# Space feed-forward: turning back and adding each batch's output one batch later

### Which function is being tuned?

```python
x = x + y
h2 = _rmsnorm(x, g2)
ffn = jnp.einsum('btf,df->btd', jax.nn.silu(jnp.einsum('btd,fd->btf', h2, W_ffn1) + b_ffn1), W_ffn2) + b_ffn2
return x + ffn
```

### What does the change do?

The turn back of batch b is issued behind the hidden products of batch b+1 and ahead of the `turn_in` of batch b+2; its completion has a semaphore of its own. VectorE's add of batch b stands behind the norm of batch b+2 and the skip add of batch b+1. The skip adds have a semaphore of their own too. The first and the last batch are written out around a loop over the six between.

```diff
@@ -2372,16 +2372,17 @@
         xt_ps, n_ps, f_ps = sc.ps("xt_ps", [P, NT, P]), sc.ps("n_ps", [P, NT, D]), sc.ps("f_ps", [P, S])
         h_ps = [sc.ps(f"h{c}", [P, S]) for c in range(CH)]
         DN, DX = Steps(sc.sem("dve_norm"), rms_steps("x")), Steps(sc.sem("dve_xt"), "xt")
-        DV = Steps(sc.sem("dve"), "skip add")
+        DS, DV = Steps(sc.sem("dve_skip"), "skip"), Steps(sc.sem("dve"), "add")
         PX = Steps(sc.sem("pe_xt"), "xt")
-        PE = Steps(sc.sem("pe"), " ".join(f"h{c}" for c in range(CH)) + " f turn", ahead=2)
+        PE = Steps(sc.sem("pe"), " ".join(f"h{c}" for c in range(CH)) + " f", ahead=2)
+        PT = Steps(sc.sem("pe_turn"), "turn")
         AC = Steps(sc.sem("act"), " ".join(f"hid{c}" for c in range(CH)) + " ft")
         PO = Steps(sc.sem("pool"), "x_rstd")
         with nc.Block() as block:
 
             @block.vector
             def _(dve):
-                for s in (DN, DX, DV):
+                for s in (DN, DX, DS, DV):
                     s.lead(dve)
 
                 def norm(b):
@@ -2395,24 +2396,32 @@
                     dve.tensor_scalar(xt[i][:, :], xt_ps[:, :, :].rearrange("p t c -> p (t c)"), PACK_S.of(wt, "g2"),
                                       None, ALU.mult).then_inc(*DX("xt"))
 
-                def batch(b, i, more):
-                    hb, xb = h[:, bass.ds(b * NT, NT), :], x[:, bass.ds(b * NT, NT), :]
-                    if more:
-                        norm(b + 1)
-                    dve.tensor_tensor(xb, xb, hb, ALU.add).then_inc(*DV("skip"))
-                    if more:
-                        turned(b + 1, 1 - i)
-                    dve.wait_ge(DV.sem, DV.at(b, "skip"))
-                    dve.wait_ge(PE.sem, PE.at(b, "turn"))
+                def skip(b):
+                    xb = x[:, bass.ds(b * NT, NT), :]
+                    dve.tensor_tensor(xb, xb, h[:, bass.ds(b * NT, NT), :], ALU.add).then_inc(*DS("skip"))
+
+                def add(b):
+                    xb = x[:, bass.ds(b * NT, NT), :]
+                    dve.wait_ge(DS.sem, DS.at(b, "skip"))
+                    dve.wait_ge(PT.sem, PT.at(b, "turn"))
                     dve.tensor_tensor(xb, xb, n_ps[:, :, :], ALU.add).then_inc(*DV("add"))
+
+                def batch(b, i, late):
+                    norm(b + 1)
+                    skip(b)
+                    if late:
+                        add(b - 1)
+                    turned(b + 1, 1 - i)
 
                 norm(0)
                 turned(0, 0)
+                batch(0, 0, False)
                 with nc.vector.Fori(0, B // 2 - 1) as pair:
                     for i in range(2):
-                        batch(2 * pair + i, i, True)
-                batch(B - 2, 0, True)
-                batch(B - 1, 1, False)
+                        batch(2 * pair + i + 1, 1 - i, True)
+                skip(B - 1)
+                add(B - 2)
+                add(B - 1)
 
             @block.gpsimd
             def _(pool):
@@ -2424,6 +2433,7 @@
             def _(pe):
                 PX.lead(pe)
                 PE.lead(pe)
+                PT.lead(pe)
 
                 def turn_in(b):
                     pe.wait_ge(DN.sem, DN.at(b, "x_out"))
@@ -2432,32 +2442,45 @@
                         mm = pe.transpose(xt_ps[:, t, :], xn[:, t, :], PACK_S.of(wt, "ident"))
                     mm.then_inc(*PX("xt"))
 
-                def batch(b, i, more):
+                def hidden(b, i):
                     pe.wait_ge(DX.sem, DX.at(b, "xt"))
                     for c in range(CH):
                         pe.wait_ge(AC.sem, AC.at(b - 1, f"hid{c}"))
                         pe.matmul(h_ps[c][:, :], PACK_S.of(wt, "w_ffn1")[:, c * P:(c + 1) * P], xt[i][:, :],
                                   start=True, stop=True).then_inc(*PE(f"h{c}"))
-                    if more:
-                        turn_in(b + 1)
+
+                def out(b):
                     pe.wait_ge(AC.sem, AC.at(b - 1, "ft"))
                     for c in range(CH):
                         pe.wait_ge(AC.sem, AC.at(b, f"hid{c}"))
                         mm = pe.matmul(f_ps[:, :], PACK_S.of(wt, "w_ffn2")[:, c * D:(c + 1) * D], hid[c][:, :],
                                        start=(c == 0), stop=(c == CH - 1))
                     mm.then_inc(*PE("f"))
+
+                def turn_out(b):
                     pe.wait_ge(AC.sem, AC.at(b, "ft"))
                     pe.wait_ge(DV.sem, DV.at(b - 1, "add"))
                     for t in range(NT):
                         mm = pe.transpose(n_ps[:, t, :], ft[:, t * P:(t + 1) * P], PACK_S.of(wt, "ident"))
-                    mm.then_inc(*PE("turn"))
+                    mm.then_inc(*PT("turn"))
+
+                def batch(b, i):
+                    hidden(b, i)
+                    turn_out(b - 1)
+                    turn_in(b + 1)
+                    out(b)
 
                 turn_in(0)
+                hidden(0, 0)
+                turn_in(1)
+                out(0)
                 with nc.tensor.Fori(0, B // 2 - 1) as pair:
                     for i in range(2):
-                        batch(2 * pair + i, i, True)
-                batch(B - 2, 0, True)
-                batch(B - 1, 1, False)
+                        batch(2 * pair + i + 1, 1 - i)
+                hidden(B - 1, 1)
+                turn_out(B - 2)
+                out(B - 1)
+                turn_out(B - 1)
 
             @block.scalar
             def _(act):
@@ -2469,7 +2492,7 @@
                         act.activation(hid[c][:, :], h_ps[c][:, :], ACT.Silu, bias=PACK_S.of(wt, "b_ffn1")[:, c:c + 1])\
                            .then_inc(*AC(f"hid{c}"))
                     act.wait_ge(PE.sem, PE.at(b, "f"))
-                    act.wait_ge(PE.sem, PE.at(b - 1, "turn"))
+                    act.wait_ge(PT.sem, PT.at(b - 1, "turn"))
                     act.activation(ft[:, :], f_ps[:, :], ACT.Identity, bias=PACK_S.of(wt, "b_ffn2")).then_inc(*AC("ft"))
```

### What does the profiler show before the change?

One profiled execution on the slowest core, in us unless ns is written; L12 is line 12 of the kernel. 1 busy time (PEld: TensorE's weight loads), 2 busy tenths in 40 slices (PEclk: granted clock), 3 DMA queues, 4 the chain that ended last, 5 costly groups with the idle time before them and its releaser, 6 DMA issues. The chain is left out here.

```text
span 2885.7 us, 44190 instructions
## 1 busy us (share of the span) xinstructions
PE 1978.1 (69%) x10732; PEld 674.0 (23%) x10732; DVE 2045.7 (71%) x4222; ACT 1281.0 (44%) x1571; POOL 911.7 (32%) x1072
## 2 busy tenths in 40 slices
PE   4479999998667888861316766666676588887622
PEld 2112222211232222241201111111132222222321
DVE  6637777778576787757266888989935677776671
ACT  5778999995433454500014333333123335554000
POOL 2210000000132333310227888888811313332102
PEclk7789999999777999955657777777688789998555
DMA  4332111111142111120300000000001411110203
GB/s 150 90 92 62 57 53 56 56 38 32 48 113 56 46 47 42 36 91 0 106 0 0 1 0 0 0 0 0 0 0 44 130 40 46 46 47 30 87 0 106
DMA packets 131987, 133.56 MB, mean 46 GB/s; under 512 B 18240, under 2 KB 120768, under 8 KB 131648
## 3 DMA queue, kind: packets, MB, share of 16 engines
q1 hardware_dynamic: 130624, 129.95, 15.4%
q0 software_dynamic: 1280, 2.62, 0.3%
HBM read 68.80 MB, written 57.02 MB: 44 GB/s over the span
## 5 line engine op out<-in xcount | busy, mean ns | idle before, releaser
L606 ACT ACTIVATE h_pr<-h_s 128x1024 f32<-128x1024 f32 x512 | 498.0, 1022 | 97.5 <-PE h_s L645 86.2
L945 ACT ACTIVATE layer_attn_pr<-layer_attn_s 128x1024 f32<-128x1024 f32 (+2 forms) x384 | 327.7, 882 | 335.1 <-PE layer_attn_s L995 334.8
L699 DVE TENSOR_REDUCE h_top<-h_m 128x1 f32<-128x512 f32 x512 | 333.7, 681 | 104.7 <-PE h_m L622 103.8
L2317 POOL TENSOR_TENSOR all_v<-ss_st,ss_c_sb 128x512 f32<-128x512 f32 x256 | 328.7, 1296 | 75.3 <-DVE ss_st L2254 71.5
L930 POOL TENSOR_SCALAR_AFFINE_SELECT layer_attn_pr<-layer_attn_pr 128x256 f32<-128x256 f32 (+1 forms) x384 | 185.5, 483 | 497.2 <-ACT layer_attn_pr L945 497.0
L967 PE MATMUL layer_attn_m<-layer_attn_ks,layer_attn_qs 64*128 64x128 bf16 (+3 forms) x1024 | 278.4, 315 | 50.0 <-DVE layer_attn_top L1075 37.6
L1075 DVE CUSTOM_DVE_ANT_0 layer_attn_masked_m<-layer_attn_m,layer_attn_ramp 128x384 bf16<-128x384 f32 (+1 forms) x512 | 303.2, 614 | 13.2 <-PE layer_attn_m L967 6.1
L2254 DVE TENSOR_TENSOR_SCAN ss_st<-ss_decay,ss_u 128x512 f32<-128x512 f32 x256 | 310.0, 1211 | 0.0
L658 PE MATMUL h_o<-h_pr,h_vq 128*32 128x512 f32 x2048 | 274.5, 608 | 0.5 <-ACT h_pr L606 0.5
L645 PE MATMUL h_s<-h_qs,h_ks 64*128 64x512 bf16 x1024 | 222.9, 386 | 6.9 <-ACT h_pr L606 5.6
L1071 DVE TENSOR_REDUCE layer_attn_top<-layer_attn_m 128x2 f32<-128x256 f32 (+1 forms) x256 | 142.9, 560 | 104.0 <-PE layer_attn_m L971 98.9
(11 more groups left out here) (349 smaller groups left out, 3185.1 us busy)
## 6 DMA issues: line engine op xcount, KB each, us to landing
layer_attn_qs<-stack_q SPq DMA_DIRECT2D x128, 98.0 KB
h_ks<-stack_k SPq DMA_DIRECT2D x128, 96.0 KB
stack_q<-heads_layer_q_part SPq DMA_DIRECT2D x96, 128.0 KB, 2.3
stack_k<-heads_layer_k_part SPq DMA_DIRECT2D x96, 128.0 KB, 2.3
layer_attn_ks<-stack_k SPq DMA_DIRECT2D x128, 96.0 KB
expert_planes<-layer_experts_in_zeros SPq DMA_DIRECT2D x16, 512.0 KB, 2.9
h_qs<-stack_q SPq DMA_DIRECT2D x64, 98.0 KB
stack_q<-heads_h_q_part SPq DMA_DIRECT2D x48, 128.0 KB, 2.3
```

What stands on the lines that cost most here:

```text
L606: act.activation(pr[2 * (p % 2) + p2][:, :, :], s_ps[p2][:, :, :], ACT.Exp, scale=1.0)\
L699: dve.tensor_reduce(top[g % 2][:, j % 2, j // 2, qt:qt + 1], m_ps[(g + n) % 2][:, :], AX.X, ALU.max, negate=True).then_inc(m_read, 1)
L945: act.activation(pr_of(g, u)[:, :, 0:w], s_ps[u % 2][:, :, 0:w], ACT.Exp, scale=SCALE)\
L2317: pool.tensor_tensor(hc[j % HC], st[j % STATES][:, :], c_sb[f][:, :], ALU.mult)\
```

### How fast was the old version?

| what | value |
|---|---|
| time, median of three | 2891.19 us (2886.99 to 2901.08) |
| the profiled execution's own time | 2887.43 us |
| its span | 2885.7 us |
| TensorE's mean granted clock in it | 0.809 of full speed |
| first hidden product of the stage starts | 2109.2 us |
| last add of the stage starts | 2188.53 us |
| stretch 2120 to 2172 us (52.00 us): TensorE, VectorE, ScalarE, GpSimd busy | 43.70, 22.57, 18.40, 5.03 us |
| granted clock in that stretch | 1.00 |
| stretch 2109.2 to 2120 us: TensorE busy, granted clock | 10.50 us, 0.72 |

### What was predicted before the run?

TensorE was taken to bound the stage, with two waits per batch. Gains of 11.4 us over six batches and 1.6 us at the first, less 0.5 us and possible loop costs, left about 12.5 us: 2878 us, between 2870 and 2887.

### What happened to the run time?

The edit saved 0.50% of the run time.

| what | before | after |
|---|---|---|
| time, median of eight runs each | 2895.26 us (2886.99 to 2902.00) | 2880.68 us (2872.84 to 2884.87) |
| ratio, with its 95% interval | | 0.9950 (0.9933 to 0.9968) |
| the profiled execution's own time | 2887.43 us | 2877.67 us |
| its span | 2885.7 us | 2876.0 us |
| start of the first hidden product | 2109.22 us | 2111.43 us |

The kernel became faster by 14.6 us in the medians, half a per cent; by the interval the gain lies between 9 and 19 us. The stage alone, read from the two traces, became shorter by 14.65 us.

A forecast was written before the change was run, and what follows sets the result against it.

The forecast's parts named there:

- TensorE's two waits: In every batch TensorE stands 0.69 us behind the hidden products and 0.93 us behind the output products.
- The root of the norm's wait: VectorE's next norm follows the output add, so the 0.69 us wait stems from the 0.93 us wait for ScalarE's copy.
- input copied some 2.5 us earlier: At the turn back, ScalarE's copy is done some 2.5 us ahead, under the next hidden products.
- VectorE's chain for a batch: Norm 3.4 us, skip add, output add and copy at 0.7 to 0.75 us each, about 6 us together.
- The time of a batch: On TensorE without waits, two sets of products at 3.44 us and two turns at 0.50 us: 7.9 us, from 9.79.
- The first batch: At the start of the stage, its turn back leaves the path, a gain of 1.6 us.
- The last batch: At the end of the stage, a turn comes between its products, a loss of 0.5 us.
- The 0.2 us that some passes of the loop might cost: In the loop over the middle batches, some turns may cost 0.2 us each.
- a gain within half a per cent: For the whole kernel, a result within 0.5% had chance 0.54, against 0.42 for faster by over 0.5%.
- a fall of the clock under denser matmuls: TensorE at its lower clock for half the stage, four batches 7.9 us more each, net 19 us slower; slower had 0.04.

### Why was the prediction right, and which of its terms were off?

**The main cause of the gain is that TensorE's two waits of every batch are gone.** From one set of hidden products to the next, a batch of the stage took 9.79 us before and 7.74 us after. In the steady part of the stage TensorE had stood idle for 11.1 us of 72.84 us; after the change it is 0.9 us of 59.34 us. The two waits themselves were 0.69 and 0.93 us a batch, 1.62 of the 2.05 us gained. Most of the rest is what a wait costs beside its idle time. The eight matmuls of a set of products are recorded with 3.60 us, but in a stream the next group starts 3.44 us behind their start, so each wait also ends an overlap of 0.16 us; and each of the two turns, begun behind a wait, took 0.05 to 0.06 us longer to the next start than in a stream. The whole stage became shorter by 14.65 us, 13.5 us without the 1.15 us that its first eight matmuls gained from an earlier rise of the clock. The whole kernel went from 2895.26 to 2880.68 us, ratio 0.9950 (0.9933 to 0.9968).

**Which engine sets the pace.** The prediction said that TensorE bounds the stage, and that it waits behind the hidden products for the norm and behind the output products for ScalarE's copy. Both hold, and both orders had to change to take the waits away. With VectorE's order changed alone, a batch took 8.81 us: the wait for the norm was gone, the one for the copy stayed at 0.78 us. With TensorE's order changed alone, a batch took 13.69 us and the kernel 2912.97 us, ratio 1.0080 (1.0053 to 1.0106): the add, still ahead of the norm, then hung on the late turn back and held the norm up with it. VectorE's order alone brings 0.98 us a batch. TensorE's brings another 1.07 us, but only on top of it. These shares are read from the traces; the whole kernel's medians, 2884.80 us with VectorE's order alone and 2880.68 us with both, lie only 4.1 us apart and were taken in different sets of runs.

**The root of the norm's wait.** The prediction said that the norm's wait has its root in the wait for ScalarE's copy, by way of the add that stands ahead of the norm. Its second half holds, its first does not. In the kernel before, this add and the end of the norm were

```profile
2121.35 0.69 DVE L2407 TENSOR_TENSOR all_x<-all_x,sf_n_ps 128x512 f32 x1 [4.17 <-PE sf_n_ps L2452]
...
2124.68 0.69 DVE L139 SCALAR_TENSOR_TENSOR sf_xn<-all_h,sf_st 128x512 f32<-128x512 f32 x1 [1.12 <-POOL sf_st L153]
```

The add starts 0.20 us behind the next hidden products (2121.15 us), and from its start to the end of the norm go 4.02 us, longer than the 3.60 us of these products, however long TensorE had waited ahead of both. And with VectorE's order changed alone the norm's wait was gone, although TensorE still waited 0.78 us for the copy. So the root is the add's place ahead of the norm. That kernel also has the new semaphores and the first batch written out, but the one with TensorE's order changed alone has them too and became slower; they are not what takes the wait away.

**Slack under the new order.** Forecast was that the turn back would find its input copied some 2.5 us earlier. ScalarE's copy now ends at 2129.26 us and the turn back starts at 2131.80 us, 2.5 us later. The normed input is ready 2.7 us ahead of its turn. VectorE's chain for a batch was put at about 6 us, though its terms (3.4 + 0.7 + 0.7 + 0.75 us) add up to 5.6 us. It is 7.61 us from one copy of the turned input to the next, less 2.32 us of waiting for the turn back, so 5.3 us, of which 1.12 us is the wait for GpSimd within the norm. Both are well inside the batch.

**The time of a batch.** Forecast was 7.9 us from 3.44 us for each set of products and 0.50 us for each turn. The products took that. The turns took 0.44 us: the 0.50 us had been read from turns that TensorE began after a wait, and here they stand in a stream. The gain was so put at 1.9 us a batch where 2.05 us were measured, at 11.4 us where six batches gave 12.3 us.

The Trainium skill, "TensorE: Matmul & The Clock Gate", section "Step-by-step: what each phase is for", says that matmuls stay in program order and that only weight loads are pulled ahead of matmuls under way. The traces agree. After the change the weight load of the first turn back starts at 2123.63 us, 0.43 us ahead of its own matmul at 2124.06 us and under the last hidden product:

```profile
2123.63 0.14 PEld L2464 LDWEIGHTS sf_n_ps<-space_wt_s,sf_ft 128*128 128x128 f32 x1 [0.24 <-issue]
```

In the kernel before, the first two Silu outputs of a batch were written by 2123.75 us, and still the output products that read them started only at 2125.93 us, behind the turn in that waited until 2125.43 us:

```profile
2122.30 1.45 ACT L2469 ACTIVATE sf_hid<-sf_h,space_wt_s 128x512 f32<-128x512 f32 x2 [1.78 <-PE sf_h L2439]
```

So TensorE can't step over a turn that waits, and the order in which it is given its work had to be changed by hand.

**The ends.** The first batch was to gain 1.6 us. The distance to the second set of hidden products went from 11.93 to 9.19 us, 2.74 us, of which 1.15 us is the earlier rise of the clock, which is luck, and 1.59 us the change. The last batch was to lose 0.5 us for the turn now between its products. From its hidden products to the last add it went from 8.66 to 9.01 us, 0.35 us: the turn costs 0.44 us, and the last wait for ScalarE fell by 0.08 us. The 0.2 us that some passes of the loop might cost didn't come at all: TensorE has no gap at any of them.

**The sum.** 12.3 + 1.6 - 0.35 is 13.5 us of the change's own, where 11.4 + 1.6 - 0.5 = 12.5 us were forecast. Of the 1.0 us between them 0.9 us lies in the six batches, nearly all of it the price of a turn (0.44 for 0.50 us, twelve times), and 0.15 us in the last batch. The 0.2 us for a pass of the loop was named but had no share in the 12.5 us. The gain between the medians is 14.6 us with an interval of 9 to 19 us, which can't tell 12.5 from 13.5 us; the traces do. That the forecast time of 2878 us came so near the 2880.68 us measured is in part luck: it was reckoned from 2891.19 us, and the median of before rose to 2895.26 us. The forecast also took a gain within half a per cent for likelier than a larger one, and the measured 0.50% lies on that border. Run four times over, the stages together were 56.6 us shorter in the medians and 52.1 us in the profiled spans, 13 to 14 us a pass; from pass to pass, with the first products taken off, it was 13.50, 13.58 and 13.48 us. The single profiled spans differ by only 9.7 us, since the layers ahead of the stage and behind it, which the change doesn't touch, came out 2.2 and 2.7 us longer. Over six profiles the part behind the stage lies between 695.85 and 700.77 us, and with the stage run four times it is 696.3 us before and 696.1 us after. So nothing of the gain is given back behind the stage.

**The way it could have been slower.** The prediction named a fall of the clock under denser matmuls, for 2910 us. It didn't happen: the granted clock was 1.00 over the 59.34 us behind the first products. The clock fell by the opposite way, with TensorE's order changed alone, behind gaps of 4.2 to 4.3 us. There the turn in and the output products took 5.46 us where the kernel before needs 0.50 + 3.44 = 3.94 us at the full clock; the granted clock was 0.71, between the levels of 1.2 and 2.4 GHz. The waits of 0.7 to 0.9 us before the change had not brought it down.

### What carries over to other kernels?

Where the bounding engine ends each step with a small operation that waits for another engine's copy of what it has just made, issue that operation behind the next step's first products, and count what the copy then has in slack. Before moving it, follow who waits for its result: each engine takes its work in order, so the consumer must be moved behind whatever the bounding engine needs next, or the later result holds that up and can cost more than the wait did. Take the price of a small operation from a place where it stands in a stream, and when the gain is near the spread of the total, repeat the stage in both kernels and compare those.

### What did the runs show of the hardware that had not been expected?

The time of the eight matmuls with which the stage starts, behind about 5 us and then 0.9 us of standstill, is not a property of the kernel. Their recorded length in the kernel before was 6.63 us with the stage run once and 5.49, 5.67, 5.71 and 5.78 us with it run four times; in the changed kernel it was 5.48 us and 6.63, 6.16, 5.92 and 5.80 us. The granted clock over them was 0.54 in a pass with 6.63 us and 0.66 in one with 5.48 us. The Trainium skill, "TensorE: Matmul & The Clock Gate", section "What's actually happening", says that the same kernel can show different numbers of slow matmuls from run to run. The profiles agree: in the first pass the same eight matmuls took 6.63 us in one profile of the kernel before and 5.49 us in the other. A difference of 1.2 us at the head of a stage is so no evidence for or against a change.

A gap on TensorE can cost more than its own length: with TensorE's order changed alone, it stood 4.2 to 4.3 us in every batch, and the twelve matmuls behind each gap took about 1.5 us more than at the full clock, a third of the gap on top of it.
